# Routing worked out between the parts of the shared expert tiles, for two mixture-of-experts layers

**Profiler page.** One profiled execution on the slowest core, in us unless ns is written; L12 is line 12 of the kernel. 1 busy time (PEld: TensorE's weight loads), 2 busy tenths in 40 slices (PEclk: granted clock), 3 DMA queues, 4 the chain that ended last, 5 costly groups with the idle time before them and its releaser, 6 DMA issues. The chain is left out here.

```text
span 3457.7 us, 56175 instructions
## 1 busy us (share of the span) xinstructions
PE 2862.5 (83%) x18048; PEld 2063.6 (60%) x18048; DVE 1870.2 (54%) x3356; ACT 1442.8 (42%) x2756; POOL 1764.2 (51%) x2118
## 2 busy tenths in 40 slices
PE   3888679888998875885899999899985899791994
PEld 1333255555555542332899999755565899461993
DVE  2566344444344422775776666455545676442764
ACT  0555334333343322663545555344443565110552
POOL 1011243344333422232998888645545887644886
PEclk7999889999999987997999999999997999895997
DMA  7222100000000005531666666300005786202884
GB/s 190 49 50 49 54 4 2 2 22 10 29 2 3 3 4 97 93 71 47 228 217 207 204 211 205 120 19 19 13 1 175 222 233 195 70 13 81 230 231 139
DMA packets 160283, 330.00 MB, mean 95 GB/s; under 512 B 22547, under 2 KB 88310, under 8 KB 159606
## 3 DMA queue, kind: packets, MB, share of 16 engines
q1 hardware_dynamic: 143222, 292.24, 29.5%
q0 software_dynamic: 9216, 25.18, 2.1%
q10 hardware_dynamic: 7680, 10.50, 1.8%
HBM read 244.99 MB, written 47.19 MB: 85 GB/s over the span
## 5 line engine op out<-in xcount | busy, mean ns | idle before, releaser
L937 POOL TENSOR_TENSOR exp_h_low<-exp_hidden,exp_h_high 128x256 fp32r<-128x256 f32 x464 | 506.3, 1091 | 145.3 <-DVE exp_hidden L1079 144.4
L976 PE MATMUL exp_H<-exp_x_high,exp_w_high 128*128 128x256 f32 x1856 | 532.8, 287 | 24.9 <-DVE exp_hidden L1079 14.4
L976 PE MATMUL exp_H<-exp_x_low,exp_w_high 128*128 128x256 f32 x1856 | 531.4, 286 | 0.0
L976 PE MATMUL exp_H<-exp_x_high,exp_w_low 128*128 128x256 f32 x1856 | 531.2, 286 | 0.0
L1027 ACT ACTIVATE exp_w_high<-exp_raw 128x768 fp32r<-128x768 f32 x464 | 388.8, 839 | 123.3 <-DMA exp_raw<-in_L_weights 123.3
L931 POOL TENSOR_TENSOR exp_w_low<-exp_raw,exp_w_high 128x256 fp32r<-128x256 f32 x464 | 380.2, 820 | 77.4 <-ACT exp_w_high L1027 77.3
L1071 DVE TENSOR_TENSOR exp_w_low<-exp_raw,exp_w_high 128x512 fp32r<-128x512 f32 x464 | 362.6, 782 | 73.7 <-ACT exp_w_high L1027 73.7
L1079 DVE TENSOR_TENSOR exp_h_high<-exp_gated,exp_H 128x256 fp32r<-128x256 f32 x464 | 194.4, 419 | 342.2 <-ACT exp_gated L1039 268.5
L976 PEld LDWEIGHTS exp_H<-exp_x_high,exp_w_high 128*128 128x128 f32 x1856 | 362.7, 195 | 27.1 <-issue 15.4
L1039 ACT ACTIVATE exp_gated<-exp_H 128x256 f32<-128x256 f32 x464 | 178.4, 384 | 475.3 <-PE exp_H L976 420.1
L976 PEld LDWEIGHTS exp_H<-exp_x_high,exp_w_low 128*128 128x128 f32 x1856 | 362.6, 195 | 0.0
(11 more groups left out here) (275 smaller groups left out, 5777.1 us busy)
## 6 DMA issues: line engine op xcount, KB each, us to landing
exp_raw<-in_L_weights SPq DMA_DIRECT2D x124, 768.0 KB, 4.4
exp_raw<-in_L_weights SPq DMA_DIRECT2D x216, 384.0 KB, 3.6
exp_X<-xs SPq DMA_DIRECT2D x85, 256.0 KB, 4.3
os<-const_sb SPq DMA_DIRECT2D x85, 256.0 KB, 4.7
l_stack<-l_HL SPq DMA_DIRECT2D x224, 64.0 KB, 2.3
cr_stack<-cr_HL SPq DMA_DIRECT2D x128, 64.0 KB, 2.6
cr_stack<-cr_HL ACTq DMA_DIRECT2D x128, 64.0 KB, 2.6
xs<-zeros SPq DMA_DIRECT2D x1, 5888.0 KB, 24.4
```

Source lines behind the costliest of these rows:

```text
L937: nc.gpsimd.tensor_tensor(h_low[:, f, :], hidden[:, f % 2, :], h_high[:, f, :], ALU.subtract)\
L976: ins = nc.tensor.matmul(H[f % RING][:, a * TS:(a + 1) * TS], w[u][:, f, cols], x[u][:, c, :], start=(c == 0 and k == 0), stop=(c == DC - ...
```

**Old kernel.**

| what | value |
|---|---|
| the profiled execution | 3459.5 us, its span 3457.7 us |
| VectorE's routing operations in L1, first and last start | 1616.66 and 1633.09 us |
| the same in L2 | 2600.48 and 2616.97 us |
| first weight load issued, L1 and L2 | 1635.87 and 2619.63 us |
| first `H` matmul, L1 and L2 | 1643.9 and 2625.17 us |
| last `O` matmul, L1 and L2 | 2218.1 and 2935.8 us |
| TensorE matmuls started from 2700 to 2800 us (L2) | 785 |
| one product (`h_high` or `hidden`) on VectorE, mean | 0.419 and 0.413 us |
| one split of `w13` on VectorE, of `w2` on GpSimd, mean | 0.782 and 0.820 us |
| rows of a tile, from the issue of the load to landing, median | 4.3 us |
| an indirect DMA on `slot`, from issue to landing, median | 2.7 us |

**Computes.**

```python
# one mixture layer, in outline (L1: F = 1024, L2: F = 512)
logits = x @ router                      # 2048 tokens x 8 experts
gates, idx = top_2(softmax(logits))      # L2: bias added to the logits
routed = sum(gates[:, c] * ffn(x, expert=idx[:, c]) for c in range(2))
shared = ffn(x, expert="shared")         # silu(x @ w1) * (x @ w3) @ w2
out = residual + routed + shared         # with scales per layer
```

**Change tried.** L1 and L2 get a function of their own, `shared_and_routed`; L3 keeps `route` and `expert_tiles`. The copy of the rows to `xs` is gone: tiles 0 to 7 are transposed from on-chip memory. The shared weights are loaded once and split into both buffers, and tiles 2 to 7 neither load nor split any. The routing is cut into 16 parts, and VectorE does one after each unit from unit 8 (L1) or unit 4 (L2) on, counted over all tiles. In tiles 0 to 7 VectorE makes `h_low`, and GpSimd issues the 32 scatters in one go once the slots are there. The rows of tile 8 are loaded when all scatters are done; the queue asks for them ahead of the store of tile 4 (L1) or tile 5 (L2).

```diff
+def route_part(nc, dve, k, C, moe, R, counts, logits, bias_bc, slot, gate, tile_expert,
+               chain, done, shifted, selected, expo_done, counted, placed):
...
+    def link(ins):
+        done[0] += 1
+        ins.then_inc(chain, 1)
+        dve.wait_ge(chain, done[0])
...
+    if k == 0:
+        if bias_bc is None:
+            link(v.tensor_copy(L[:], logits[:]))
+        else:
+            link(v.tensor_tensor(L[:], logits[:], bias_bc.unsqueeze(1).to_broadcast([P, TT, E]), ALU.add))
+        link(v.tensor_reduce(top[:], L[:], AX.X, ALU.max))
+        link(v.tensor_tensor(prio[:], L[:], over_e(top[:]), ALU.is_equal))
+        link(v.tensor_tensor(L2[:], L[:], over_e(top[:]), ALU.subtract))
+        v.sem_inc(shifted, 1)
+    elif k == 1:
+        choose(0)
+    elif k == 2:
+        link(v.scalar_tensor_tensor(L[:], sel[:, 0], NEG, L2[:], ALU.mult, ALU.add))
+        link(v.tensor_reduce(top[:], L[:], AX.X, ALU.max))
+        link(v.tensor_tensor(prio[:], L[:], over_e(top[:]), ALU.is_equal))
...
+    elif k == 13:
+        for c in range(2):
+            link(v.tensor_tensor(work[:, c], sel[:, c], start_t[:].unsqueeze(1).to_broadcast([P, TT, E]),
+                                 ALU.mult))
+        link(v.tensor_reduce(place[:], work[:], AX.X, ALU.add))
+    elif k == 14:
+        link(v.tensor_tensor(place[:], place[:], loc[:], ALU.add))
+        link(v.tensor_scalar(slot, place[:], float(SHARED * TS), None, ALU.add))
+        v.sem_inc(placed, 1)
+    elif k == 15:
+        link(v.tensor_tensor(tecmp[:], end_t[:].unsqueeze(1).to_broadcast([P, ROUTED, E]),
+                             C["tile_ids"].unsqueeze(2).to_broadcast([P, ROUTED, E]), ALU.is_le))
+        link(v.tensor_reduce(te[:, SHARED:], tecmp[:], AX.X, ALU.add))
+        link(v.tensor_scalar(te[:, SHARED:], te[:, SHARED:], float(E - 1), None, ALU.min))
+        link(v.tensor_copy(tile_expert, te[:]))
+        v.sem_inc(placed, 1)
...
+def shared_and_routed(nc, names, C, ident, moe, logits, bias_bc, gate, xs, os_, tile_expert, XN_all, slot,
+                      zeroed, scattered, before, Y):
...
+    QUARTERS, PER = 4, NF // 4
+    TILES = ROUTED + SHARED
+    ROUTE_AT = 4 if NF == 4 else NF
+    PLACED_IN = (ROUTE_AT + ROUTE_PARTS) // NF
+    ROWS_OF_8 = 5 if NF == 8 else 6
+    TE = TT * E
+    PAIRS = TILES // 2
...
+    def nth(i):
+        if isinstance(i, int) and i < SHARED:
+            return min(i + 1, 2)
+        return i - SHARED + 3
+    def own_weights(i):
+        return not isinstance(i, int) or i < 2 or i >= SHARED
...
+                def store(i):
+                    sp.wait_ge(out_copied, 2 + i + 1)
+                    sp.dma_start(os_[bass.ds(i * TS, TS), :].rearrange("(s p) d -> p s d", p=P), Y)\
+                        .then_inc(stored, 16)
+                def turn(i):
+                    sp.wait_ge(rows_turned, i + 2)
+                    load_rows(i + 2)
+                    load_weights(i + 2)
+                sp.sem_inc(stored, 16)
+                for q in range(QUARTERS):
+                    load_quarter(E, q)
+                for i in range(1, SHARED - 1):
+                    if i == PLACED_IN:
+                        sp.wait_ge(placed, 2)
+                        load_weights(SHARED)
+                    if i == ROWS_OF_8:
+                        sp.wait_ge(scattered, before + 2 * TT * 16)
+                        load_rows(SHARED)
+                    store(i - 1)
+                with sp.Fori(SHARED // 2 - 1, PAIRS - 1) as pair:
+                    for u in range(2):
+                        i = 2 * pair + u + 1
+                        turn(i)
+                        store(i - 1)
+                for i in range(TILES - 3, TILES):
+                    store(i)
+                sp.wait_ge(stored, 16 * (TILES + 1))
...
+                for i in range(2):
+                    for f in range(NF):
+                        split_w2(i, i, f)
+                pool.wait_ge(zeroed, 16)
+                pool.wait_ge(placed, 1)
+                for t in range(TT):
+                    for c in range(2):
+                        pool.indirect_dma_start(xs, bass.IndirectOffsetOnAxis(ap=slot[:, c, t:t + 1], axis=0),
+                                                XN_all[:, t, :], None).then_inc(scattered, 16)
+                for f in range(NF):
+                    split_w2(SHARED, 0, f)
+                with pool.Fori(SHARED // 2, PAIRS) as pair:
+                    for u in range(2):
+                        tile(2 * pair + u, u)
+                tile(2 * PAIRS, 0, True)
...
+                def turn_rows(i):
+                    shared = isinstance(i, int) and i < SHARED
+                    if not shared:
+                        pe.wait_ge(rows_landed, 16 * (i - SHARED + 1))
+                    if not shared or i:
+                        pe.wait_ge(rows_split, i)
+                    for c in range(DC):
+                        for s in range(HALF):
+                            ins = nc.tensor.transpose(turned[:, c * TS + s * P:c * TS + (s + 1) * P],
+                                                      XN_all[:, 2 * i + s, c * P:(c + 1) * P] if shared
+                                                      else X[:, s, c * P:(c + 1) * P], ident[:])
+                    ins.then_inc(rows_turned, 1)
...
+                        first(i, u, f)
+                        if isinstance(i, int) and i * NF + f == ROUTE_AT + 9:
+                            pe.wait_ge(selected, 1)
+                            for at, name in ((0, "upper"), (2 * TE, "ones")):
+                                ins = nc.tensor.matmul(counts[:, at:at + 2 * TE], C[name],
+                                                       R["sel"][:].rearrange("p c t e -> p (c t e)"),
+                                                       start=True, stop=True)
+                            ins.then_inc(counted, 1)
+                        if f == TURN - 1 and not last:
+                            turn_rows(i + 1)
...
+                def round_weights(i, u, f):
+                    if f % PER == 0:
+                        act.wait_ge(landed[f // PER], 16 * (1 if isinstance(i, int) and i < 2 else nth(i) - 1))
+                    nc.scalar.activation(w_high[u][:, f, :], raw[:, f, :], ACT.Copy).then_inc(weights_rounded, 1)
...
+                        nc.scalar.activation(gated[:, f % 2, :], H[f % RING][:, 0:TS], moe.func)\
+                            .then_inc(gate_ready, 1)
+                        if not last:
+                            if own_weights(i + 1 if isinstance(i, int) else i):
+                                round_weights(i + 1, 1 - u, f)
+                            if f == TURN:
+                                round_rows(i + 1, 1 - u)
+                        if isinstance(i, int) and i * NF + f == ROUTE_AT + 3:
+                            act.wait_ge(shifted, 1)
+                            nc.scalar.activation(R["expo"][:], R["L2"][:], ACT.Exp).then_inc(expo_done, 1)
+                    if not first:
...
+                        ins.then_inc(hidden_ready, 1)
+                        if not last:
+                            if own_weights(i + 1 if isinstance(i, int) else i):
+                                split_w13(i + 1, 1 - u, f)
+                            if f == TURN:
+                                split_rows(i + 1, 1 - u)
+                        if isinstance(i, int) and i < SHARED:
+                            dve.wait_ge(hidden_ready, RING + i * NF + f + 1)
+                            nc.vector.tensor_tensor(h_low[:, f, :], hidden[:, f % 2, :], h_high[:, f, :],
+                                                    ALU.subtract).then_inc(hidden_split, 1)
+                            if i * NF + f == ROUTE_AT:
+                                dve.wait_ge(w13_split, 2 * NF)
+                                dve.wait_ge(w2_split, 2 * NF)
+                            part = i * NF + f - ROUTE_AT
+                            if 0 <= part < ROUTE_PARTS:
+                                route_part(nc, dve, part, C, moe, R, counts, logits, bias_bc,
+                                           slot[:, :, 0:TT], gate, tile_expert, chain, done, shifted, selected,
+                                           expo_done, counted, placed)
...
@@ -3141,9 +3608,15 @@
 
         def experts(moe, bias_bc, dst):
             n = len(moes_done)
-            route(nc, names, C, moe, logits, bias_bc, slot[:, :, 0:TT], gate[:], tile_expert[:], Y_all, xs, zeroed, n == 0)
-            expert_tiles(nc, names, ident, moe, xs, os_, tile_expert, Y_all, slot, scattered, n * 2 * TT * 16,
-                         C["rope_c"].rearrange("p (s d) -> p s d", s=TS // P))
+            before = n * 2 * TT * 16
+            Y = C["rope_c"].rearrange("p (s d) -> p s d", s=TS // P)
+            if moe.shared:
+                shared_and_routed(nc, names, C, ident, moe, logits, bias_bc, gate[:], xs, os_, tile_expert[:], Y_all,
```

(314 more changed lines are left out.)

**Predicted.** TensorE was taken to bound the kernel in the routed tiles but not in the shared ones, where it waited for h_low. Savings of 34 us in L1 and 23 us in L2 gave 57 us, from 3470 to 3413 us, range 3394 to 3431.

**Effect.** The edit saved 1.5% of the run time.

The kernel after takes 3418.41 us (median of 4 runs, 3414.54 to 3422.93), the kernel before, timed beside it, 3471.61 us (3469.17 to 3476.61). The ratio is 0.9845, with a 95% interval of 0.9828 to 0.9863: 53.2 us less.

A forecast was written before the change was run, and what follows sets the result against it.

The forecast's parts named there:

- The routing stages: Both layers, first routing operation to first weight load: removed, 19 us each, 38 us in all, all on the path.
- The holes in the shared tiles: L1 and L2, TensorE gaps after scatter batches: removed, about 23 us in L1, 20 plus some 6 us in L2.
- the new wait: L2, TensorE waits for tile 8's rows behind the 32 scatters: about 17 us, plus a slow restart.
- absorb `h_low` and the routing parts: Shared tiles: VectorE needs near 2.2 us per unit against TensorE's 2.15 us, which four H banks absorb.
- The loss kept for tile 0: Tile 0, with w13 splits too, a unit takes some 2.3 us: 7 us lost in L1, 4 us in L2.
- the 34 forecast: L1's saving: 19 + 23 - 7 = 35 us or a little less, taken as 34.
- a slow restart: L2, behind the wait for tile 8's rows: added to the 17 us wait, 18 us taken off together.
- instead of 23: L2's saving: 19 + 26 - 4 - 18 = 23 us.
- the sum of 57 us: Whole kernel: L1's 34 us and L2's 23 us saved together, from 3470 to 3413 us.

**Why the prediction was right, and where two of its terms were off.**

The main cause of the gain is that TensorE no longer stands still while VectorE routes: the time from the last logits to the first expert matmul fell from 29.8 to 9.2 us in L1 and from 30.1 to 11.1 us in L2, 39.6 us of the 55.6 us by which the changed stages became shorter in the traces (53.2 us timed, ratio 0.9845). Not all of it comes from spreading the routing over the tiles: with L2's routing put back in one piece, but the weights loaded beside it and the rows taken from on-chip memory, the start took 24.1 us, so 6.0 of L2's 19.0 us need no spreading. The second is that GpSimd's scatters no longer stand in front of `h_low`: with `h_low` moved to VectorE alone, and the rest of the kernel as before, L1's tiles fell from 574.2 to 555.2 us, and to 553.7 us with the whole change.

- The routing stages were put at 19 us each, all on the path. They measured 20.6 and 19.0 us. This step held in size, and the trace before shows why: from the logits to the first rows TensorE had nothing but four short counting matmuls. What it left open is that loading beside the routing would have won 6.0 us of L2's 19.0 by itself.
- The holes in the shared tiles were laid to GpSimd, since VectorE waited 7.45 us for `h_low` behind a batch of six scatters (the wait stands in tile 6, not in tile 5 as the heading of its row has it). The run with `h_low` moved alone confirmed it. The rest of the change in L1's tiles, the loads and splits of the shared weights that the run kept among it, was worth 1.5 us net. In L2 the same move gave only 13.8 us of the 25.9 us that were to be had (310.6 us before against 284.7 us with the new wait taken out); there the rest needs fewer weight loads and splits, or fewer scatters in front of them, and which of the two stays open.
- VectorE was said to absorb `h_low` and the routing parts at about 2.2 us per unit. It did: it was busy for 22.96 of 24.7 us while TensorE issued 206 matmuls at 0.12 us, which is 2.0 us per unit of 18. `h_low` took 0.42 us there.
- The loss kept for tile 0, 7 us in L1 and 4 us in L2, was a mis-sized term: it was taken off the gain, though the kernel before lost nearly as much there. Its tile 0, from first `H` to first `O` matmul, lasts 15.0 us in L1 and 8.7 us in L2 before, 16.2 and 8.3 us after. Only 1.2 us net of L1 are the change's. The load on VectorE is real all the same: with `h_low` moved there alone, and every weight still loaded, tile 0 of L1 took 18.6 us, at a granted clock of 0.69 against 0.88 before; how much of that is VectorE's work and how much the clock no run takes apart. L1 saved 41.1 us instead of the 34 forecast, 1.6 us more in the start and 5.5 us more in the tiles.
- The new wait of L2 was named, at the right tile and for the right reason, and its size was missed: 17 us and a slow restart, 18 in the sum, against 27.7 us of standing still and 30.4 us by the run in which only 4 of the 32 scatters were issued. Two inputs were short. A scatter was priced at its own 0.96 us, but one starts every 1.27 us, since GpSimd pauses 0.30 us between them: all 32 took 41 us instead of 32. And the slots were ready 47.9 us after the first `H` matmul (2631.4 - 2583.5), not 42; 2.5 us of that VectorE spent waiting for the counting matmuls. The first scatter started 1.1 us behind the slots. On the other side TensorE came to the wait about 67 us after its first `H` matmul instead of 64, and from the end of the last scatter the landing and the load of the rows took 4.4 us instead of 7. Together these make the 27.7 us. The slow restart, put at 1 us, cost some 2.7 us, the rest of the 30.4. L2 saved 14.5 us instead of 23.

So the sum of 57 us came out near the 53.2 us measured partly by luck: L1 was 7 us better than forecast and L2 8.5 us worse, and the two errors cancel. With the routing of L2 put back ahead of tile 0 the kernel took 3394.1 us, 24 us less than with the whole change: in L2 the interleaving hid 13.0 us and cost 31.4 us, because the scatters take 40 us on GpSimd, the shared tiles only some 67 us, and slots that come 48 us in leave too little. In L1, where the tiles last twice as long, the same interleaving costs nothing: the queue asked for tile 8's rows at 1738.3 us and TensorE turned them at 1764.6 us, without a wait.

**What to carry to other kernels.**

Before a serial stage is spread over the work behind it, follow its consumers: the last slot, not the routing's length, set L2's time. Price a chain of DMAs from one engine by the distance between starts, never by the duration of one, and take away from a gain only what the change adds, not a loss that the old kernel already had in the same place. A term checked in each layer by itself finds what a sum of two layers hides.

**What the runs showed of the hardware.**

- Back to back, an indirect DMA of 128 rows of 1 KB occupies GpSimd for 0.96 us and is followed by 0.30 us in which nothing starts: 40.0 us from the first of 32 to the last.
- While TensorE stood still for 27.7 us its granted clock was 0.50, which is the lower of its two levels (1.2 of 2.4 GHz), and it stayed there for the first matmuls behind the wait: 24 in 5 us, 0.21 us each. From 2684 us on it was 1.00 again, with 53 matmuls in 6 us, 0.11 us each. Over the 35 us around the wait it averages 0.56.
- VectorE's split of `w13` and GpSimd's own subtractions slow each other down; in the two pairs below the one that starts second is the longer one. In the kernel before, in L1, GpSimd starts first:

```profile
1784.13 0.72 POOL L937 TENSOR_TENSOR exp_h_low<-exp_hidden,exp_h_high 128x256 fp32r<-128x256 f32 x1
1784.17 1.25 DVE L1071 TENSOR_TENSOR exp_w_low<-exp_raw,exp_w_high 128x512 fp32r<-128x512 f32 x1
```

  In the kernel after, in L1, VectorE starts first:

```profile
1783.67 0.69 DVE L1522 TENSOR_TENSOR exp_w_low<-exp_raw,exp_w_high 128x512 fp32r<-128x512 f32 x1
1783.82 1.14 POOL L1369 TENSOR_TENSOR exp_h_low<-exp_hidden,exp_h_high 128x256 fp32r<-128x256 f32 x1 [1.03 <-DVE exp_hidden L1530]
```

  The Trainium skill, "SBUF — State Buffer", section "Who interferes with whom", says that a VectorE instruction with two inputs in SBUF contends with a GpSimd instruction that reads SBUF, and that the ports they share are locked exclusively. The trace agrees: all four rows read two tiles of SBUF, and the second of each pair is longer, 1.25 against 0.69 us on VectorE and 1.14 against 0.72 us on GpSimd. If VectorE waited for the end of GpSimd's 0.72 us, that was 0.68 us, and 0.68 + 0.69 = 1.37 us is an upper bound close to the 1.25 us seen; on GpSimd the same sum is 0.54 + 0.72 = 1.26 us against 1.14 us.
